# A feature-crossing tower on one core: one more slice of the outer products on ScalarE, a second batch of shared inner pairs, and new orders on three engines

## The edit

ScalarE makes five of the 16 slices of layer 1 in batches 0 to 14, not four, so VectorE's pieces of layer 1 there have eleven `z` and not twelve; layer 2 stays at four. VectorE makes a quarter of the inner pairs of batch 6 too. Between the last two `sum_pairs` of the last batch TensorE does 14 transposes whose result is not used. The orders of ScalarE and TensorE in a frame, and of all three engines in the last frame, are changed.

```diff
-WARM = {"first": 28, "second": 22, "tail": 10, "end": 8}
+WARM = {"first": 28, "second": 22, "last": 14, "tail": 10, "end": 8}
-VECTOR_INNER = (1,)
+VECTOR_INNER = (1, 6)
-SLICES = 4
+SLICES = {1: 5, 2: 4}
...
-            return SLICES if (b, layer) < (LAST - 1, 2) else 0
+            return SLICES[layer] if (b, layer) < (LAST - 1, 2) else 0
+
+        def sliced_count(b, layer):
+
+            return sum(SLICES.values()) * b + sum(SLICES[at] for at in range(1, layer + 1))
...
-                    dve.wait_ge(sliced, SLICES * (2 * b + layer))
+                    dve.wait_ge(sliced, sliced_count(b, layer))
...
             multiply(LAST, 2)
+            outer_pieces(LAST - 1, 1)
             multiply(LAST, 3)
-            outer_pieces(LAST - 1, 1)
             multiply(LAST, 4)
...
-                for g in range(NF - SLICES, NF):
+                for g in range(NF - slices(b, layer), NF):
...
                 sum_outer(b - 2, 2, OP // 2, OP)
+                rectify(b - 1, 4)
                 copy_tile(b, 2, 1)
-                rectify(b - 1, 4)
...
+            move_z0(LAST - 1)
+            move_feat(LAST - 2)
+            slice_outer(LAST - 1, 1)
             copy_tile(LAST, 3, 0)
-            move_zs(LAST - 1)
-            move_feat(LAST - 2)
+            copy_tile(LAST, 3, 1)
             rectify(LAST, 0)
-            copy_tile(LAST, 3, 1)
-            move_z0(LAST - 1)
+            mlp_in(LAST, "mlp_a")
             square(LAST, 0)
             square(LAST, 1)
-            slice_outer(LAST - 1, 1)
-            mlp_in(LAST, "mlp_a")
...
             sum_outer(LAST - 1, 2, 0, 4)
+            sum_outer(LAST - 1, 2, 4, 8)
             rectify(LAST, 4)
             move_yt(LAST)
             move_zs(LAST)
-            sum_outer(LAST - 1, 2, 4, 8)
             copy_y_last()
             move_z0(LAST)
             mlp_in(LAST, "mlp_c")
+            sum_outer(LAST, 1, 0, 2)
             move_feat(LAST - 1)
-            sum_outer(LAST, 1, 0, 2)
             sum_outer(LAST, 1, 2, 4)
             sum_outer(LAST, 1, 4, 6)
+            tail_move(0, 0)
             sum_outer(LAST, 1, 6, 8)
-            tail_move(0, 0)
...
+                contract(b - 1, "i1")
                 transpose_tile(b, 2, 1)
-                contract(b - 1, "i1")
+                transpose_tile(b, 3, 0)
+                sum_pairs(b - 1, 4)
+                turn_y(b - 1)
                 contract(b, "u0")
-                sum_pairs(b - 1, 4)
-                transpose_tile(b, 3, 0)
-                turn_y(b - 1)
                 fold_z0(b - 1)
                 contract(b, "u1")
...
             sum_pairs(LAST, 3)
+            keep_warm("last")
             sum_pairs(LAST, 4)
+            turn_y(LAST)
             fold_z0(LAST)
-            turn_y(LAST)
             mlp_in(LAST, "mlp_c")
```

More of the change, by code:

```diff
@@ L490, in _ @@
                 multiply(b, 2)
+                outer_pieces(b - 1, 1)
                 if b == 0:
                     inner_pairs_first(2)
-                outer_pieces(b - 1, 1)
                 multiply(b, 3)
@@ L660, in _ @@
                 slice_outer(b - 1, 1)
+                move_feat(b - 2)
                 copy_tile(b, 3, 1)
                 rectify(b, 0)
-                move_feat(b - 2)
                 square(b, 0)
@@ L666, in _ @@
                 mlp_in(frame, "mlp_a")
+                copy_tile(b + 1, 0, 0)
                 sum_outer(b - 1, 1, 0, OP // 2)
-                copy_tile(b + 1, 0, 0)
                 sum_outer(b - 1, 1, OP // 2, OP)
@@ L675, in _ @@
                 rectify(b, 1)
-                rectify(b, 2)
+                move_yt(b)
                 copy_tile(b + 1, 1, 0)
                 copy_tile(b + 1, 1, 1)
-                move_yt(b)
+                rectify(b, 2)
                 sum_outer(b - 1, 2, 0, OP // 2)
                 rectify(b, 3)
+                copy_tile(b + 1, 2, 0)
                 mlp_in(frame, "mlp_c")
-                copy_tile(b + 1, 2, 0)
             sum_outer(LAST - 2, 2, 4, 8)
+            rectify(LAST - 1, 4)
             copy_tile(LAST, 2, 1)
+            move_zs(LAST - 1)
             sum_outer(LAST - 2, 2, 8, 12)
-            rectify(LAST - 1, 4)
             sum_outer(LAST - 2, 2, 12, 16)
+            move_z0(LAST - 1)
+            move_feat(LAST - 2)
+            slice_outer(LAST - 1, 1)
             copy_tile(LAST, 3, 0)
-            move_zs(LAST - 1)
-            move_feat(LAST - 2)
+            copy_tile(LAST, 3, 1)
             rectify(LAST, 0)
-            copy_tile(LAST, 3, 1)
-            move_z0(LAST - 1)
+            mlp_in(LAST, "mlp_a")
             square(LAST, 0)
             square(LAST, 1)
-            slice_outer(LAST - 1, 1)
-            mlp_in(LAST, "mlp_a")
+            sum_outer(LAST - 1, 1, 0, 4)
             rectify(LAST, 1)
-            sum_outer(LAST - 1, 1, 0, 4)
             sum_outer(LAST - 1, 1, 4, 8)
             sum_outer(LAST - 1, 1, 8, 12)
+            sum_outer(LAST - 1, 1, 12, 16)
             mlp_in(LAST, "mlp_b")
@@ L705, in _ @@
             rectify(LAST, 3)
-            sum_outer(LAST - 1, 1, 12, 16)
             sum_outer(LAST - 1, 2, 0, 4)
+            sum_outer(LAST - 1, 2, 4, 8)
             rectify(LAST, 4)
@@ L909, in keep_warm @@
             def keep_warm(when):
-                out = turn_ps[:, 0:P] if when == "end" else zs_ps[:, 0:P]
+                out = t_ps[:, 0, 0, :] if when == "last" else turn_ps[:, 0:P] if when == "end" else zs_ps[:, 0:P]
                 for _ in range(WARM[when]):
@@ L935, in _ @@
                 transpose_tile(b, 3, 1)
-                contract(b, "u2")
                 mlp_in(frame, "mlp_a")
                 transpose_tile(b + 1, 0, 0)
+                contract(b, "u2")
                 mlp_in(frame, "mlp_b")
+                sum_pairs(b, 0)
                 contract(b, "sq")
+                contract(b, "u3")
                 transpose_tile(b + 1, 0, 1)
-                contract(b, "u3")
                 form_yt(b)
@@ L946, in _ @@
                 transpose_tile(b + 1, 1, 1)
-                sum_pairs(b, 0)
                 sum_pairs(b, 1)
+                transpose_tile(b + 1, 2, 0)
                 contract(b, "u5")
+                mlp_in(frame, "mlp_c")
                 contract(b, "i0")
-                mlp_in(frame, "mlp_c")
-                transpose_tile(b + 1, 2, 0)
                 sum_pairs(b, 2)
                 sum_pairs(b, 3)
-            turn_y(LAST - 1)
+            contract(LAST - 1, "i1")
             transpose_tile(LAST, 2, 1)
             transpose_tile(LAST, 3, 0)
-            contract(LAST - 1, "i1")
+            sum_pairs(LAST - 1, 4)
+            turn_y(LAST - 1)
+            fold_z0(LAST - 1)
             contract(LAST, "u0")
-            sum_pairs(LAST - 1, 4)
             contract(LAST, "u1")
             form_feat(LAST - 2)
-            fold_z0(LAST - 1)
             transpose_tile(LAST, 3, 1)
@@ L966, in _ @@
             contract(LAST, "u2")
+            mlp_in(LAST, "mlp_b")
             contract(LAST, "sq")
             contract(LAST, "u3")
-            contract(LAST, "i0")
-            mlp_in(LAST, "mlp_b")
             sum_pairs(LAST, 0)
             sum_pairs(LAST, 1)
+            contract(LAST, "i0")
             contract(LAST, "u4")
             contract(LAST, "i1")
+            form_yt(LAST)
+            sum_pairs(LAST, 2)
             contract(LAST, "u5")
-            sum_pairs(LAST, 2)
-            form_yt(LAST)
             sum_pairs(LAST, 3)
+            keep_warm("last")
             sum_pairs(LAST, 4)
+            turn_y(LAST)
             fold_z0(LAST)
-            turn_y(LAST)
             mlp_in(LAST, "mlp_c")
```

## The program it belongs to

```python
e = stack([tbl_f[ids[:, f]] for f in range(16)], axis=1)       # 2048 x 16 x 256, fp32
x, xk = e, e
for i in range(3):
    z = einsum('bfe,bge->bfge', x, xk).reshape(B, 256, 256)     # pairs (f, g)
    z = einsum('bcl,oc->bol', swapaxes(z, 1, 2), Ws[i]) + bs[i][None, :, None]
    z = sum(relu(z), axis=-1)                                   # 2048 x 16
    outs.append(z)
    xk = broadcast_to(z[:, :, None], (B, 16, 256))
h = concatenate([concatenate(outs, 1), dense_ctx], 1)           # 2048 x 64
h = relu(h @ W_top1 + b_top1); h = relu(h @ W_top2 + b_top2)
y = h @ W_top3                                                  # 2048 x 1
```

## Baseline

| | us |
|---|---|
| median of three runs (lowest to highest) | 574.83 (574.69 to 575.37) |
| the profiled execution, and its span | 575.14, 573.0 |
| VectorE busy (share of the span) | 550.0 (96%) |
| ScalarE busy | 497.9 (87%) |
| TensorE busy | 469.1 (82%) |
| GpSimd busy | 469.4 (82%) |
| one ScalarE slice (128 x 256), mean; four of them in a row | 0.692; 2.13 |
| shared inner pairs on VectorE, the two smaller forms | 0.682 and 0.415 |
| inner pairs on GpSimd, all of a distance-1 form, and without the shared quarter | 3.499 and 1.818 |
| the distance-2 and distance-3 forms whole | 2.392 and 1.287 |
| the first distance-1 operation of a batch to that of the next on GpSimd (471.40 to 505.25) | 33.85 |
| twelve products and four pieces on VectorE (479.09 to 512.33) | 33.24 |

### Its profile

One profiled execution on the slowest core, in us unless ns is written; L12 is line 12 of the kernel. 1 busy time (PEld: TensorE's weight loads), 2 busy tenths in 40 slices (PEclk: granted clock), 3 DMA queues, 4 the chain that ended last, 5 costly groups with the idle time before them and its releaser, 6 DMA issues.

```text
span 573.0 us, 10721 instructions
## 1 busy us (share of the span) xinstructions
PE 469.1 (82%) x4000; PEld 191.0 (33%) x4000; DVE 550.0 (96%) x326; ACT 497.9 (87%) x1427; POOL 469.4 (82%) x354
## 2 busy tenths in 40 slices
PE   5678777877768787888889789788879888798978
PEld 5224223332323333333333333233333323233324
DVE  1999999999999999999999999999999999999985
ACT  1244978999898999999999999999998999999676
POOL 6777888888888888888888888888888888889711
PEclk9799899999999999999999999999989999899989
DMA  3443212212212222212211221221221221120000
GB/s 99 118 140 93 66 47 75 65 47 74 63 56 69 65 57 65 72 53 62 74 56 56 75 59 55 73 65 56 65 68 54 65 75 55 57 74 2 1 1 0
DMA packets 14332, 35.41 MB, mean 62 GB/s; under 512 B 5493, under 2 KB 5879, under 8 KB 14266
## 3 DMA queue, kind: packets, MB, share of 16 engines
q0 software_dynamic: 12288, 33.57, 20.4%
q1 hardware_dynamic: 1994, 1.17, 0.8%
HBM read 34.71 MB, written 0.01 MB: 61 GB/s over the span
## 4 chain that ended last, share of the span: by engine, by line
DVE 65%; issue 15%; ACT 10%; POOL 5%; PE 4%; DMA 1%; DVEq 0%; ACTq 0%; POOLq 0%
DVE prod L398 53%; DVE outer L446 10%; ACT outer L599 5%; POOL x_rows L323 3%; POOL intra L337 2%; PE z_ps L790 1%; ACT outer L589 1%; ACT sq L544 1%; DVE outer L464 1%; PE turn_ps L862 1%; DMA x_rows<-in_tbl,ids_sb 1%; DVE intra L411 1%; ACT relu L555 1%; ACT xt L536 0%; PE t_ps L900 0%
## 5 line engine op out<-in xcount | busy, mean ns | idle before, releaser
L398 DVE TENSOR_TENSOR prod<-t_ps,xt 128x2048 f32<-128x2048 f32 x190 | 420.3, 2281 | 2.4 <-PE t_ps L753 2.4
L323 POOL DMA_INDIRECT x_rows<-in_tbl,ids_sb x256 | 245.8, 960 | 71.8 <-issue 68.3
L599 ACT ACTIVATE outer<-outer,bias_sb 128x256 f32<-128x256 f32 x487 | 241.2, 508 | 8.6 <-DVE outer L446 8.6
L790 PE MATMUL z_ps<-prod,w_sb 128*32 128x512 f32 x1520 | 187.9, 612 | 53.1 <-DVE prod L398 49.4
L337 POOL TENSOR_TENSOR intra<-xt 128x1024 f32<-128x1024 f32 (+4 forms) x90 | 210.3, 2356 | 3.6 <-PE z_ps L790 2.2
L446 DVE TENSOR_TENSOR outer<-y_ps,z_all 128x1536 f32<-128x1536 f32 (+2 forms) x66 | 110.5, 1717 | 3.1 <-ACT outer L599 1.8
L536 ACT ACTIVATE xt<-t_ps 128x512 f32<-128x512 f32 x128 | 74.5, 598 | 29.9 <-PE t_ps L753 27.5
L753 PE MATMUL t_ps<-ident,x_rows 128*128 128x128 f32 x512 | 80.2, 286 | 22.0 <-DVE prod L398 9.8
L599 ACT ACTIVATION_READ_ACCUMULATOR outer<-outer,bias_sb 128x1 f32 x487 | 97.7, 201 | 0.0
L790 PEld LDWEIGHTS z_ps<-prod,w_sb 128*32 128x32 f32 x1520 | 45.2, 110 | 143.6 <-issue 82.7
L753 PEld LDWEIGHTS t_ps<-ident,x_rows 128*128 128x128 f32 x512 | 55.3, 142 | 81.4 <-issue 50.8
(11 more groups left out here) (59 smaller groups left out, 197.0 us busy)
## 6 DMA issues: line engine op xcount, KB each, us to landing
x_rows<-in_tbl,ids_sb POOLq DMA_INDIRECT x256
w_sb<-in_w SPq DMA_DIRECT2D x1, 512.0 KB
feat<-in_dense SPq DMA_DIRECT2D x1, 128.0 KB
w_sb<-in_w SPq DMA_DIRECT2D x1, 128.0 KB
ids_sb<-in_ids SPq DMA_DIRECT2D x1, 120.0 KB, 2.0
ident<-in_identity SPq DMA_DIRECT2D x1, 64.0 KB, 1.9
w_sb<-in_w0t SPq DMA_DIRECT2D x1, 64.0 KB, 2.3
sel_sb<-in_sel SPq DMA_DIRECT2D x1, 48.0 KB, 2.4
```

The lines of the kernel that those rows point to most:

```text
L323: pool.indirect_dma_start(out=x_rows[:, par, f, :], out_offset=None, in_=tables[f], in_offset=bass.IndirectOffsetOnAxis(ap=ids_sb[:, NF * ...
L398: dve.tensor_tensor(prod[:, m % PROD_RING, half, :].rearrange("p (f g s) -> p f g s", f=QF, g=QF), t_ps[:, tbank(b, q, half), :, :].unsque ...
L599: act.activation(outer[:, o // OP, o % OP, :], outer[:, o // OP, o % OP, :], ACT.Relu, bias=bias12_sb[:, layer - 1, o:o + 1], accum_out=z_ ...
L790: mm = pe.matmul(z_ps[j * GR:(j + 1) * GR, m % 2, 0:n], w0_sb[:, half, slot, :], src[:, half, j * n:(j + 1) * n], start=(slot == 0 and hal ...
```

## A guess before measuring

VectorE was taken to set the pace in the frames, with GpSimd no less full. Gains of 2.0 us there and 0.4 at the end, less 0.6 for slice waits, made 1.8 us less: 573.0 us, range 571.2 to 575.0.

## On the chip

New time over old: 1.0031, so close to no change.

The changed kernel takes 577.36 us (median of 30 runs, 576.08 to 579.13) against 575.16 us (30 runs) for the kernel before. The ratio is 1.0031, with a 95% interval of 1.0018 to 1.0045: about 1.8 us slower by the ratio (the two medians lie 2.2 us apart). The profiled execution took 578.08 us, 0.7 us above the median, and its span is 576.0 us (573.0 before).

A forecast was written before the change was run, and what follows sets the result against it.

The forecast's parts named there:

- VectorE's saving: Layer 1 pieces: 30 pieces save 0.13 us each, 4.0 us, less 2.0 us for batch 6's shared pairs; VectorE gains 2.0 us.
- The named way to the other side: Frames with the small network: ScalarE lacks room, VectorE waits 0.4 us in 15 frames, 6 us, about 577 us; slower: chance 0.12.
- such waits: VectorE's waits on ScalarE's longer slices: 0.6 us taken off the gain.
- GpSimd's gain: GpSimd, relieved of half of one set of pairs, gains about 3.3 us, more than VectorE.
- late pairs: GpSimd's last inner pairs, late in the last frames as it falls behind 0.6 us a frame; to come no later than now.
- The tail: End of the kernel: 0.8 us gained by filled waits, 0.4 us lost by the later `rectify` of the last pair.
- The rectified last pair behind four more sums: End of the kernel: `rectify` moves behind about 2 us of sums; last `z0` perhaps 0.4 us later relative to VectorE.
- two filled waits: End: `turn_y` ahead of four matmuls of 3.48 us, two sums between row copy and feature copy; 0.8 us gained.
- 14 idle transposes: TensorE, between the last two `sum_pairs` of the last batch: they lie in a wait and change nothing countable.

## Looking back

### Why the prediction was wrong

**The outcome and its cause.** The prediction was about 573 us, 1.8 us faster. The kernel became 1.8 us slower (ratio 1.0031, 1.0018 to 1.0045), because the new orders of the last frame make GpSimd start its last pairs and products late, and VectorE's sums beside them (each adds the bias, rectifies and sums one channel's products) stand still until GpSimd's products end. The old orders of the last frame put back, with everything else of the change kept, took 573.75 us (ratio 0.9980, 0.9955 to 1.0005); the new orders of the last frame alone in the kernel before took 581.04 us (1.0110).

**VectorE's saving was right.** It was put at 4.0 us saved by one `z` fewer in 30 pieces, less 2.0 us for the pairs of batch 6. The pieces fell from 1.749 to 1.614 us, 4.05 us in all; the pairs of batch 6 took 2.06 us; and VectorE began the last frame at 510.52 us where it had been 512.33. In two variants with the same frames these pairs took about 0.7 us more, and VectorE began the last frame only at 511.67 and 511.75 us, so the gain is not that sharp.

**The named way to the other side gave the right time for a wrong reason.** It said that ScalarE has no room for the fifth slice, that VectorE waits 0.4 us for slices in each of 15 frames, and that the kernel takes 577 us. The 577.36 us measured agree with it by luck: VectorE waited for slices 1.2 us in the whole kernel, in two places, against 1.0 us before. The 0.6 us that the prediction itself took off for such waits came out as 0.2 us.

**The step that failed: GpSimd's gain was carried to the end.** The prediction said that GpSimd, 3.3 us lighter, would bring its late pairs no later than now, and it put nothing down for the new order on ScalarE ahead of those pairs. GpSimd did finish batch 14's pairs 2.9 us earlier. But in the last frame ScalarE now makes the five slices (2.51 us) ahead of the copies of the last quad of features, two halves, which GpSimd needs for its last pairs, and it rectifies the last pair of batch 14 four sums sooner, for which it stood still 2.77 us. GpSimd waited 5.82 us for the copies, where it had waited 0.55, and its last pairs began at 527.27 us and not at 524.89. The prediction read the end of the kernel only behind that point. With the two copies alone moved ahead of the slices, GpSimd began at 523.67 us and the kernel took 573.19 us (0.9981), 2.9 us less than the changed kernel.

**The wait that was not seen: VectorE beside GpSimd.** Four of VectorE's sums, each 0.47 us alone, lie beside GpSimd's last products. Before, the first took 3.01 us and ended 0.3 us behind GpSimd; after, two took 1.00 and 4.78 us, and the second ended 0.3 us behind GpSimd again. The trace counts this as busy time, so no wait shows, and VectorE's 96% hid 2.5 us already before the change. With these four sums on ScalarE, and GpSimd as late as ever (527.00 us), the kernel took 572.62 us (0.9957), 4.2 us less than the changed kernel. The Trainium skill, in "SBUF — State Buffer", section "Who interferes with whom", states that a VectorE instruction with two SBUF inputs contends with a GpSimd instruction that reads SBUF, and that one with at most one SBUF input, outside VectorE's two-port performance modes, does not. The traces agree: the sums read two tensors in SBUF and are held; the pieces have one operand in PSUM and took 4.49 us for two, both partly beside GpSimd's products and without them.

**The tail was mis-sized.** The rectified last pair behind four more sums was put at 0.4 us; the stretch up to the last batch's first pieces grew by 1.08 us (8.11 to 9.19). TensorE waited 4.73 us there and its clock then fell to 0.50. The pair put back behind four sums took 574.73 us (0.9995), 2.1 us less than the changed kernel. The 0.8 us counted for two filled waits came out as 0.26 us in the traces (8.28 to 8.02), on either side with TensorE at half clock in that stretch; where it kept its clock the stretch took 6.6 to 7.1 us. The 14 idle transposes ended 4.7 us before the next matmul and did not keep the clock. They were not tried alone, but the kernel with the two copies moved still has them, so they are not the main loss.

**The sum, read from the two traces.** -1.81 us up to the last frame, +3.96 to layer 2's pieces of batch 14, +1.08 to the last batch's first pieces, -0.26 to its second, +0.03 behind: 3.0 us between the two spans of 573.0 and 576.0 us. In the +3.96 lies TensorE's contraction of batch 14's last pairs at half clock, 1.3 us longer than in three variants with the same wait ahead of it (2.79 and 1.50 us), and the traced execution is 0.7 us above the median. The gains of the single repairs (2.9, 4.2 and 2.1 us) do not add up either: all the old orders of the last frame together gave back 2.9 us. So the path is shown, and the share of each step in the median's 1.8 us is not.

### What to carry to other kernels

When a change shortens the steady frames and also reorders the last one, follow each engine's first wait in the new last frame by itself: an engine that arrives earlier gains nothing if the order ahead of what it waits for has grown. An instruction that takes several times its usual duration, with no idle time before it, can be a wait in disguise: compare its end with what the neighbouring engines do, and look which of its operands lie in SBUF. The cheap repairs were two moved lines (the copies that feed another engine before the work that feeds one's own) or giving the held work to an engine that isn't held.

### What the hardware showed that was not expected

- A VectorE sum of 0.47 us over two SBUF tensors took up to 4.79 us beside a GpSimd multiplication of 4.6 us. At the seam between GpSimd's two multiplications one sum slipped through, and the second multiplication then took 4.75 us and not 4.59.
- The steady frames have it too: VectorE's largest multiplication of the shared pairs, both inputs in SBUF, took 0.95 us in batch 1 of the kernel before, where no GpSimd multiplication ran beside it, but in batch 6 it took 1.13 us in the changed kernel, where it began 0.3 us before a GpSimd multiplication ended, and 1.81 us in the variant with the sums on ScalarE, where it began 1.0 us before.
- TensorE's granted clock fell to its lower level, 1.2 GHz (0.50 of full speed), behind waits of 2.75 and 4.73 us near the end, and 1.6 us after the end of one of 2.16 us; it stayed at 2.4 GHz (1.00) behind waits of 0.65, 1.62 and 1.90 us in other kernels of this study. But one wait of 1.88 us at 512.6 us was followed by a granted clock of 0.50, and three others of 1.89 to 1.91 us at the same place by 1.00. Four matmuls of 128 x 512 took 1.88 us at the full clock and up to 3.57 us behind such a fall. That this makes part of the spread of single times (576.08 to 579.13 us) is likely but not shown.
